# One of four sequences per unit: gathered table rows in place of dense products

## The edit

The dense part keeps three sequences (384 columns) in sums, exponentials, evictions, mixes and products. For the fourth, VectorE finds the numbers of the 16 best keys of each half, adds them to the row numbers of the 54 candidate pairs, finds the places of the 16 best candidates, and picks their row numbers with a comparison, a multiplication and a reduction over 16 x 54 elements. GpSimd issues 16 indirect DMAs per unit, each of which brings one row of 128 floats to each of 128 partitions; when they have landed it multiplies them by the softmax weights and adds them up in four halving steps. TensorE turns that sum into the last 128 columns of the accumulator in PSUM. The gather of a unit is issued after the sum of the unit before it, and the row numbers have one buffer: VectorE writes them after that sum too.

```diff
+DENSE = GS - 1
+NDENSE = DENSE * T
+CANDIDATES = 54
...
+    table_rows = np.concatenate([table.reshape(HEADS * KEYS * KEYS, 2 * F), np.zeros((KEYS * KEYS, 2 * F), f)], 0)
...
-        ins = pe.matmul(m.ps[:, c % 4, :], m.sel[:, e * 128:(e + 1) * 128], m.mixes[:, u % 2, c // SELECTORS, :], start=True,
+        ins = pe.matmul(m.ps[:, c % 4, 0:NDENSE], m.sel[:, e * 128:(e + 1) * 128], m.mixes[:, u % 2, c // SELECTORS, :], start=True,
                         stop=True)
...
-        pe.matmul(m.ps[:, 4 + u % 2, :], m.table[:, table, c * 128:(c + 1) * 128], m.wts[:, (u * CHUNKS + c) % RING, :],
+        pe.matmul(m.ps[:, 4 + u % 2, 0:NDENSE], m.table[:, table, c * 128:(c + 1) * 128], m.wts[:, (u * CHUNKS + c) % RING, :],
...
-        a.activation(m.exps[:, at, :].rearrange("p k t -> p (k t)"), m.ps[:, at, :].rearrange("p k t -> p (k t)"), ACT.Exp,
+        a.activation(m.exps[:, at, :], m.ps[:, at, 0:NDENSE], ACT.Exp,
...
-        v.scalar_tensor_tensor(flat(m.wts[:, at, :]), flat(m.ps[:, sums, :]), 0.0, flat(m.exps[:, sums, :]), ALU.is_ge,
+        v.scalar_tensor_tensor(m.wts[:, at, :], m.ps[:, sums, 0:NDENSE], 0.0, m.exps[:, sums, :], ALU.is_ge,
...
+    def dve_key_numbers(self, v, q, second):
+        m = self.m
+        for i in range(2):
+            at, half = slice(8 * second, 8 * second + 8), 2 * DENSE + i
+            values = m.rest[:, half, :] if second else self.scores_by_half(q)[:, half, :]
+            last = v.max_index(m.key_numbers[:, i, at], m.top[:, half, at], values)
+        self.link(v, last)
+    def dve_row_numbers(self, v, next_head):
+        m = self.m
+        if next_head:
+            self.link(v, v.tensor_scalar(m.first_row[:], m.first_row[:], float(KEYS * KEYS), None, ALU.add))
+        v.tensor_copy(m.by_half[:, 0, :], m.key_numbers[:, 0, :])
+        self.link(v, v.tensor_scalar(m.by_half[:, 1, :], m.key_numbers[:, 1, :], float(KEYS), m.first_row[:], ALU.mult, ALU.add))
+        at = 0
+        for a0, na, nb in stairs():
+            last = v.tensor_tensor(m.row_numbers[:, at:at + na * nb].rearrange("p (x y) -> p x y", x=na),
+                                   spread(m.by_half[:, 0, a0:a0 + na], 2, nb), spread(m.by_half[:, 1, 0:nb], 1, na), ALU.add)
+            at += na * nb
+        self.link(v, last)
+    def dve_places(self, v, second):
+        m = self.m
+        at = slice(8 * second, 8 * second + 8)
+        self.link(v, v.max_index(m.places[:, at], m.v16[:, DENSE, at], (m.cand2 if second else m.cand)[:, DENSE, :]))
+    def dve_chosen_rows(self, v, k, part):
+        m, s = self.m, self.s
+        if part == 0:
+            self.link(v, v.tensor_copy(m.places32[:], m.places[:]))
+            self.link(v, v.tensor_tensor(m.chosen[:], spread(m.order[:], 1, TOPK), spread(m.places32[:], 2, CANDIDATES),
+                                         ALU.is_equal))
+        else:
+            self.link(v, v.tensor_tensor(m.chosen[:], m.chosen[:], spread(m.row_numbers[:], 1, TOPK), ALU.mult))
+            if m.backs:
+                v.wait_ge(s["rows_summed"], k)
+            self.link(v, v.tensor_reduce(m.rows32[:], m.chosen[:], AX.X, ALU.add))
+            v.tensor_copy(m.rows[:], m.rows32[:]).then_inc(s["rows_chosen"], 1)
+    def dve_row_weights(self, v, k):
+        m, s = self.m, self.s
+        if m.backs:
+            v.wait_ge(s["rows_summed"], k)
+        v.tensor_scalar(m.row_weights[:], m.e16[:, DENSE, :], m.sum16[:, DENSE:DENSE + 1], None, ALU.mult).then_inc(s["rows_chosen"], 1)
+    def pool_gather(self, pool, u, place):
+        m, s = self.m, self.s
+        pool.wait_ge(s["rows_chosen"], 2 * u + 1)
+        if u:
+            pool.wait_ge(s["rows_summed"], u)
+        for r in range(TOPK):
+            if u:
+                pool.wait_ge(s[f"row_{r}_gathered"], 16 * u)
+            pool.indirect_dma_start(m.gathered[:, place, r, :], None, m.dram["table_rows"],
+                                    bass.IndirectOffsetOnAxis(m.rows[:, r:r + 1], 0)).then_inc(s[f"row_{r}_gathered"], 16)
+    def pool_sum_rows(self, pool, u):
+        m, s = self.m, self.s
+        if u:
+            pool.wait_ge(s["rows_chosen"], 2 * u)
+            for r in range(TOPK):
+                pool.wait_ge(s[f"row_{r}_gathered"], 16 * u)
+        rows = m.gathered[:, u % 2, :, :]
+        pool.tensor_tensor(rows, rows, spread(m.row_weights[:], 2, 2 * F), ALU.mult).then_inc(s["rows_scaled"], 1)
+        pool.wait_ge(s["rows_scaled"], u + 1)
+        for step in range(4):
+            n = TOPK >> step + 1
+            if step:
+                pool.wait_ge(s["rows_added"], 3 * u + step)
+            first, second = m.gathered[:, u % 2, 0:n, :], m.gathered[:, u % 2, n:2 * n, :]
+            if n > 1:
+                pool.tensor_tensor(first, first, second, ALU.add).then_inc(s["rows_added"], 1)
+            else:
+                if u:
+                    pool.wait_ge(s["rows_sum_turned"], u)
+                pool.tensor_tensor(m.row_sum[:], first[:, 0, :], second[:, 0, :], ALU.add).then_inc(s["rows_summed"], 1)
+    def pool_end(self, pool, units):
+        first = self.s["row_0_gathered"]
+        for r in range(TOPK):
+            pool.wait_ge(self.s[f"row_{r}_gathered"], 16 * units)
+        pool.dma_reset(range(first.num, first.num + TOPK))
+    def pe_turn_row_sum(self, pe, u):
+        m, s = self.m, self.s
+        pe.wait_ge(s["rows_summed"], u + 1)
+        pe.matmul(m.ps[:, 4 + u % 2, NDENSE:], m.row_sum[:], m.w["ident"], start=False,
+                  stop=False).then_inc(s["rows_sum_turned"], 1)
...
+                    if p == 11:
+                        lay.pe_turn_row_sum(pe, u)
...
+                other = (u + 1) % 2
+                lay.pool_sum_rows(pool, u)
                 lay.pool_front(pool, u + 1, (j * UNITS + u + 2) % groups)
+                lay.pool_gather(pool, u, other)
+            lay.pool_end(pool, UNITS)
...
         @block.vector
         def _(v):
                         lay.dve_candidates(v)
                     if p == 1:
                         lay.dve_best16(v, 0)
+                        lay.dve_row_numbers(v, (u + 1) % GROUPS == 0)
                     if p == 2:
                         lay.dve_kv(v, k, other)
                     if p == 3:
                         lay.dve_best16(v, 1)
+                        lay.dve_places(v, 0)
                     if p == 4:
                         lay.dve_best16(v, 2)
                         lay.dve_floor(v, k)
+                        lay.dve_places(v, 1)
                     if p == 5:
                         lay.dve_masked(v, k)
                         lay.dve_less_largest(v, other)
                     if p == 6:
                         lay.dve_attention_max(v, k)
                         lay.dve_less_threshold(v, other)
+                        lay.dve_chosen_rows(v, k, 0)
                     if p == 7:
+                        lay.dve_chosen_rows(v, k, 1)
                         lay.dve_split(v, k, other)
                     if p == 8:
                         lay.dve_mixes(v)
                         lay.dve_factor(v, k)
+                        lay.dve_row_weights(v, k)
                     if p in (9, 10):
                         lay.dve_first8(v, k, u % 2, p - 9)
+                    if p == 12:
+                        lay.dve_key_numbers(v, u % 2, 0)
                     if p in (11, 12):
                         lay.dve_strike8(v, u % 2, p - 11)
                     if p == 13:
                         lay.dve_out(v, k, (j * UNITS + (u + groups - 1)) % groups)
                     if p in (14, 15):
                         lay.dve_second8(v, p - 14)
+                    if p == 15:
+                        lay.dve_key_numbers(v, u % 2, 1)
```

More of the change, by code:

```diff
@@ L198, in lay_out @@
     arrays = {"pack": pack, "win": win.reshape(GROUPS, T, GS * TAPS * F), "tree_w2": tree_w2, "head": head,
-              "table": table, "sel": sel, "wide": wide}
+              "table": table, "table_rows": table_rows, "sel": sel, "wide": wide}
     return {k: np.ascontiguousarray(v) for k, v in arrays.items()}
@@ L1568 @@
              "sum", "exp", "weights", "product", "kv", "kv_turned", "values", "masked", "attn_max", "attn_exp",
-             "probs_turned", "probs_copied", "out", "out_added", "dve", "output_weights")
+             "probs_turned", "probs_copied", "out", "out_added", "dve", "output_weights", "rows_chosen", "rows_summed",
+             "rows_sum_turned", "rows_added", "rows_scaled") + tuple(f"row_{r}_gathered" for r in range(TOPK))
     def __init__(self, m, groups, heads):
@@ L1607, in pe_turn_mixes @@
         for i in range(2):
-            for b in range(GS):
-                last = pe.transpose(out[:, (i * GS + b) * T:(i * GS + b + 1) * T], m.split16[:, 2 * pair + i, b, :],
+            for b in range(DENSE):
+                last = pe.transpose(out[:, (i * DENSE + b) * T:(i * DENSE + b + 1) * T], m.split16[:, 2 * pair + i, b, :],
                                     m.ident16[:])
@@ L1706, in act_mixes @@
```

(73 more changed lines are left out.)

## What the kernel has to compute

```python
sim = jnp.einsum('pbnhd,pkhd->pbnhk', q, pk_keys)
scores, idx = jax.lax.top_k(sim, PK_TOPK)                  # 16 of 64 in each half
...
index = (idx0[..., :, None] + idx1[..., None, :]).reshape(b, n, HEADS, PK_TOPK * PK_TOPK)
score = (scores[0][..., :, None] + scores[1][..., None, :]).reshape(b, n, HEADS, PK_TOPK * PK_TOPK)
final_scores, pk_idx = jax.lax.top_k(score, FINAL_TOPK)    # 16 of 256 pairs
final_indices = jnp.take_along_axis(index, pk_idx, axis=-1)
final_scores = jax.nn.softmax(final_scores, axis=-1)
...
k = jnp.einsum('bnhk,bnhkd->bnhd', kv_scores, keys_table[ind])
v = jnp.einsum('bnhk,bnhkd->bnhd', kv_scores, values_table[ind])
```

## The kernel as it stood

| | |
|---|---|
| median of 3 runs | 4397.2 us |
| the profiled execution | 4387.9 us, span 4385.2 us |
| TensorE busy | 4039.9 us, 92% |
| VectorE busy | 3164.3 us, 72% |
| ScalarE busy | 2178.0 us, 50% |
| GpSimd busy | 127.5 us, 3% |
| mean granted TensorE clock | 0.936 |
| DMA | 51.78 MB, mean 12 GB/s |

### Profiler output for the unedited kernel

One profiled execution on the slowest core, in us unless ns is written; L12 is line 12 of the kernel. 1 busy time (PEld: TensorE's weight loads), 2 busy tenths in 40 slices (PEclk: granted clock), 3 DMA queues, 4 the chain that ended last, 5 costly groups with the idle time before them and its releaser, 6 DMA issues. The chain is left out here.

```text
span 4385.2 us, 53959 instructions
## 1 busy us (share of the span) xinstructions
PE 4039.9 (92%) x18144; PEld 2230.0 (51%) x18144; DVE 3164.3 (72%) x8788; ACT 2178.0 (50%) x3709; POOL 127.5 (3%) x268
## 2 busy tenths in 40 slices
PE   3697979898897986999999999999999999999998
PEld 2455555555555653455554455554555554555554
DVE  5475666667576664777877777777777787777786
ACT  3234343433434341555555555555555655555655
POOL 0000000000000000000000000000000000000000
PEclk9887989788887987999999999999999999999999
DMA  4000000000000000000000000000000000000000
GB/s 117 6 1 7 1 7 1 7 1 7 7 1 7 1 7 25 25 4 5 24 4 5 24 4 5 24 5 4 24 5 4 24 5 4 24 5 4 24 5 12
DMA packets 23344, 51.78 MB, mean 12 GB/s; under 512 B 10880, under 2 KB 19328, under 8 KB 20608
## 3 DMA queue, kind: packets, MB, share of 16 engines
q1 hardware_dynamic: 22896, 46.15, 3.5%
q10 hardware_dynamic: 144, 1.82, 0.1%
HBM read 46.91 MB, written 1.05 MB: 11 GB/s over the span
## 5 line engine op out<-in xcount | busy, mean ns | idle before, releaser
L1647 PE MATMUL ps<-wts,table 128*128 128x512 f32 x4096 | 1930.6, 594 | 0.0
L1721 ACT ACTIVATE exps<-ps,shift 128x1024 f32<-128x1024 f32 x1024 | 1139.0, 1113 | 1086.4 <-PE ps L1633 1086.4
L1766 DVE SCALAR_TENSOR_TENSOR wts<-ps,exps 128x1024 f32<-128x1024 f32 x1024 | 1254.0, 1225 | 544.2 <-issue 191.5
L1647 PEld LDWEIGHTS ps<-wts,table 128*128 128x128 f32 x4096 | 782.9, 191 | 642.4 <-issue 493.8
L1633 PE MATMUL ps<-mixes,sel 128*128 128x512 f16 x2048 | 616.7, 384 | 26.6 <-issue 13.9
L1086 PE MATMUL ps<-path,tree_w 128*128 128x512 f16 x2040 | 484.1, 389 | 1.6 <-ACT path L1212 1.1
L1633 PEld LDWEIGHTS ps<-mixes,sel 128*128 128x128 f16 x2048 | 185.6, 100 | 354.1 <-issue 311.9
L1086 PEld LDWEIGHTS ps<-path,tree_w 128*128 128x128 f16 x2040 | 199.9, 101 | 237.8 <-issue 19.7
L1265 DVE TENSOR_TENSOR path<-path,turn 128x2048 f16<-128x2048 f16 x224 | 268.3, 1222 | 43.5 <-PE ps L1086 38.4
L614 DVE TENSOR_TENSOR room<-room,ps 128x512 f32<-128x512 f32 x96 | 66.0, 687 | 140.5 <-PE ps L503 140.5
L1743 POOL COPY x<-input_all 128x512 f16<-128x512 f16 x66 | 40.2, 609 | 3724.7 <-PE ps L1587 1798.5
(11 more groups left out here) (276 smaller groups left out, 4854.6 us busy)
## 6 DMA issues: line engine op xcount, KB each, us to landing
table<-table_dram SPq DMA_DIRECT2D x9, 2048.0 KB, 8.3
front<-head_dram SPq DMA_DIRECT2D x66, 128.0 KB, 2.1
path<-tree_w_dram SPq DMA_DIRECT2D x16, 512.0 KB, 8.5
room<-win_dram SPq DMA_DIRECT2D x9, 640.0 KB, 3.8
path<-wide_dram SPq DMA_DIRECT2D x1, 1920.0 KB, 12.3
packed<-pack_dram ACTq DMA_DIRECT2D x1, 1774.0 KB, 12.4
wo<-head_dram SPq DMA_DIRECT2D x64, 16.0 KB, 2.0
out_dram<-h_all SPq DMA_DIRECT2D x1, 1024.0 KB, 6.3
```

The source lines that it names most:

```text
L1647: pe.matmul(m.ps[:, 4 + u % 2, :], m.table[:, table, c * 128:(c + 1) * 128], m.wts[:, (u * CHUNKS + c) % RING, :], start=c == 0, stop=c == ...
L1721: a.activation(m.exps[:, at, :].rearrange("p k t -> p (k t)"), m.ps[:, at, :].rearrange("p k t -> p (k t)"), ACT.Exp, bias=m.shift[:, 0:1] ...
L1766: v.scalar_tensor_tensor(flat(m.wts[:, at, :]), flat(m.ps[:, sums, :]), 0.0, flat(m.exps[:, sums, :]), ALU.is_ge, ALU.mult).then_inc(s["we ...
```

## Forecast, written ahead of the run

TensorE was taken as the bound before, VectorE after: a unit falls from 41 to about 39.4 us, so 64 units save some 100 us, giving 4295 us (range 4130 to 4700).

## Timing with the edit

New time over old: 1.037, so slower.

The changed kernel takes 4553.49 us (median of 4 runs, 4549.63 to 4571.68) against 4394.76 us before on the same chip: a ratio of 1.037, 95% interval 1.0339 to 1.0401. It is slower by 3.7% where faster was forecast. The profiled execution took 4571.68 us.

The account below looks back on a forecast made before the run.

Parts of the forecast that it names:

- TensorE fall to 31 to 32 us a unit: Dense lines in the memory layer: dropping a quarter of their columns saves 8.5 to 10 us of 41 us a unit.
- VectorE set the pace at 37 to 39 us: VectorE bounds the changed unit: about 35 us of work plus waits between linked operations and uneven pairs.
- VectorE at about 35 us of work: VectorE per unit: 32.5 us now, 4.3 to nearly 5 us back from narrower evictions, 7 us added by the search.
- The gathers at 20 us: GpSimd's sixteen gathers per unit: at most 34 us in sequence from plain loads landing in 2.1 us, estimated at 20.
- the sum at 9 us: GpSimd scaling and adding 3968 elements per unit: at most 13.5 us at 3.4 ns each, estimated at 9.
- the ring "about 36 us": GpSimd's closed ring per unit, next row numbers written only after the last sum: about 36 us, near the bound.
- landing, hand-over and the front: Rest of GpSimd's ring beside gathers (20 us) and sum (9 us), included in its total of about 36 us.
- The prediction's way to the other side: Gathers at 1.8 us and sum at 11 us make GpSimd's ring 46 us, about 4720 us in all; slower 0.42.

## Looking back

### Why the prediction was wrong

The prediction was 4295 us, some 100 us less than before (4130 to 4700; faster 0.53, slower 0.42); the kernel took 4553.49 us, 159 us or 3.7% more than before. It had TensorE fall to 31 to 32 us a unit, VectorE set the pace at 37 to 39 us, and GpSimd's ring of gathers and sum stay just below that, at about 36 us.

**Main cause, shown.** The changed kernel runs at the pace of a closed ring of 42.0 us a unit: chosen rows, 16 gathers, sum, front (GpSimd's preparation of the next unit's weights), queries, chosen rows. It is closed by an order that the work doesn't need: on GpSimd the next unit's front stands behind the sum of the gathered rows, TensorE's queries wait for the front (206.4 us in 1640 us of the trace), and the choice of the next 16 rows stands behind these queries in the order of TensorE and VectorE. With the front moved ahead of the sum, nothing else changed, the time fell by 137 us to 4416.3 us, and 44 of 64 units took 37.5 to 38.8 us; with VectorE's row numbers of the candidates also moved from pair 1 to pair 6 it fell to 4272.68 us, 2.7% below before, with all the added work still done. The row numbers moved alone gave 4588.69 us, 35 us more: with the ring closed they only lengthen it, and with it open the same move is worth 144 us.

**Second cause, shown.** Some of VectorE's operations stop while GpSimd scales and adds. In nine of the 64 units of the changed kernel this held up TensorE; one of them (start us, us, engine, line):

```profile
4034.28 3.61 POOL L1892 TENSOR_TENSOR gathered<-gathered,row_weights 128x2048 f32<-128x2048 f32 x1 [1.76 <-DMA gathered<-table_rows_dram,rows]
4034.43 5.94 DVE L1840 TENSOR_TENSOR row_numbers<-by_half 128x16 f32<-128x16 f32 x5
4037.96 4.54 POOL L1900 TENSOR_TENSOR gathered<-gathered 128x1024 f32<-128x1024 f32 x3
...
4042.02 0.47 PE L1664 MATMUL ps<-wo,kvT 64*128 64x64 f32 x1 [6.60 <-DVE kvT L1971]
```

VectorE's five small additions for the row numbers, which take about 0.5 us in a free unit, took 5.94 us and ended with GpSimd's first addition (4037.96 us plus the 2.36 us of its first step), and TensorE was idle for 6.60 us until the scaled keys and values (kvT) that stand behind them in VectorE's order; such units took 43.3 to 44.5 us instead of 42.0, about 19 us in all. With the front moved ahead of the sum, 16 units met the stop and took about 47 us instead of 37.6, some 150 us in all, and moving the row numbers out of its way gave 144 us. Of the same sort is the four-element TENSOR_SCALAR for the threshold, 1.0 us on average where it was 0.17 us before. Not every operation stops: the 1024 evictions, which read PSUM and one tile in SBUF, took 943 to 960 ns. The Trainium skill, page "SBUF — State Buffer", section "Who interferes with whom", says that a VectorE instruction with two SBUF inputs contends with a GpSimd instruction that reads SBUF, that a copy, cast or tensor_scalar in a 2-port mode contends with GpSimd too, and that whichever issues first then blocks the other for the whole instruction. The trace agrees: the cast of 3.29 us and the additions, of two SBUF inputs, of 3.63 us and 5.94 us each end with a GpSimd instruction. Whether the cast ran in a 2-port mode no run shows. The prediction had no term for it.

**Point by point.**
- That TensorE would need 31 to 32 us a unit after the narrowing was right: with the gather path left out a unit took 31.3 us in the steady stretch, 1640 / 806 x 16 = 32.6 us with loop ends (806 evictions in 1640 us), and the kernel 3818.86 us.
- VectorE at about 35 us of work was right: it is busy 1315.76 us in 1640 us, 34.5 us a unit, in the changed kernel. That it sets the pace at 37 to 39 us was not: only with the front and the row numbers both moved did a unit take 39.0 us, and the kernel's 4272.68 us then lie near the 4295 forecast. That nearness is partly luck, since the 39.0 us hold units of 36.6 us, VectorE's stops and long units at loop starts, which the prediction did not tell apart.
- The gathers at 20 us were right (16 x 1.25 us), and the sum at 9 us too (8.90 us).
- The step that failed was the ring "about 36 us": 20 us of gathers, 9 us of sum, and some 7 us left for "landing, hand-over and the front". Landing took 1.8 us, the front 2.0 us and the hand-over, from the end of the front to the next gather, 9.6 us: 13.4 us together, so the ring took 42.0 us and set the pace in VectorE's place. The front was counted as time of GpSimd alone. In truth it releases TensorE's queries, and only behind them do pairs 6 and 7 of TensorE, ScalarE and VectorE run on to the choice of the rows, at first at the lower clock (0.50). The ring was followed through the order that the change adds, row numbers after the sum, not through what already waited for GpSimd before the change.
- The prediction's way to the other side, a ring of 46 us and 4720 us, named the right engine, but by a gather of 1.8 us and a sum of 11 us, where 1.25 and 8.9 us were measured; the front and the queries are not in it.

### What to carry to other kernels

When an engine that was nearly idle is given a long chain, list first what other engines already wait for on it, and put that work ahead of the chain: 2 us of front behind 30 us of gather and sum made the ring that set the time here. Follow a ring through every engine's program order until it comes back to its start, and price each hand-over by the work that stands in that order. And place VectorE's operations of two SBUF inputs, its copies and casts away from GpSimd's long ones, or behind nothing that TensorE waits for.

### What the runs showed of the hardware

- A gather of one 512-byte row to each of 128 partitions holds GpSimd for 0.95 us, with 0.30 us to the next; its landing takes 2.5 us, and 16 of them 21.55 us to the start of the sum.
- GpSimd needs 3.61 us to scale 2048 elements and 2.36 us to add 1024, 1.8 to 2.3 ns an element; the 437 ns of its 128-element operation before gave 3.4 ns, too much for long ones.
- A cast of 16 elements on VectorE took 3.29 us, and additions of 8 to 16 elements took up to 3.62 us, where 0.17 us is usual, beside GpSimd's long operations; evictions that read PSUM and one SBUF tile kept to 943 to 960 ns.
- Moving one small group of VectorE's operations cost 35 us in one order of GpSimd and gave 144 us in the other: the two edits did not add up here.
